# Gate and up thresholds during the seventh output tile, first ternary slabs during the eighth, and no stage barrier for three engines

### What does this kernel compute?

```python
xn = layernorm(x)
s  = layernorm(attention(layernorm(xn) * g_norm) @ Wout) * g_out
# weight_quant(w): scale = mean(|w|) over the whole matrix; clip(round(w / scale), -1, 1) * scale
gate = act_quant(xn) @ weight_quant(w_gate).T
up   = act_quant(xn) @ weight_quant(w_up).T
y    = silu(gate) * up
down = act_quant(fwht(y)) @ weight_quant(w_down).T      # fwht: Walsh-Hadamard over 8192
out  = x + s * silu(down)
```

### What does the change do?

The partition sums of the slab sums are taken one tile earlier (`t == 5`), and the small matmul that spreads them moves ahead of the eighth tile, into the first bank of `pwo[1]`; the eighth tile begins with the other three banks and comes to the first once the thresholds have been read (`m_thr`). VectorE makes the thresholds and scales ahead of the seventh tile's statistics. The two signs and two ternaries of slab 0 are interleaved with the seventh tile's work. TensorE, VectorE and ScalarE still signal the end of stage 0 but no longer wait for the others before stage 1; SyncE and GpSimd do. The buffers `wsg` and `wt` are split in two each and laid out anew; sign and ternary of slab 1 wait for the end of the projection where their buffers share memory with its operands, and slab 0 uses one sign buffer for both halves.

```diff
@@ -195,8 +195,10 @@
         wdk = sbt_top("wdk", [128, NKEEP, D], F32, pw)
         pw.close()
         wd8k = sbt_top("wd8k", [128, NRES, D], F8)
-        wsg = sbt("wsg", [128, 2, D], BF16, fx)
-        wt = sbt("wt", [128, 2, 2, DC, 128], F8, fx)
+        wt0 = sbt("wt0", [128, 2, DC, 128], F8, fx)
+        wsg0 = sbt("wsg0", [128, D], BF16, fx)
+        wsg1 = sbt("wsg1", [128, D], BF16, fx)
+        wt1 = sbt("wt1", [128, 2, DC, 128], F8, fx)
         gs = sbt("gs", [128, 2, S], F32, fx)
         sg = sbt("sg", [128, 2, S], F32, fx)
         yv = sbt("yv", [128, S], F32, fx)
@@ -658,19 +660,22 @@
             for g in range(4):
                 tensor.wait_ge(ld_wo[g], 16)
             for t8 in range(TT):
+                if t8 == TT - 1:
+                    tensor.wait_ge(m_sum, 1)
+                    tensor.wait_ge(w_ev, 4 * (TT - 2))
+                    mm(pwo[1][:, 0:2], ones32[:], wsum[:, 0:2], True, True).then_inc(m_bc, 1)
                 for c in range(DC):
-                    for n in range(4):
+                    for n in (1, 2, 3, 0) if t8 == TT - 1 and c == 0 else range(4):
                         if c == 0 and t8 >= 2:
                             tensor.wait_ge(w_ev, 4 * (t8 - 2) + n + 1)
+                        if t8 == TT - 1 and c == 0 and n == 0:
+                            tensor.wait_ge(m_thr, 1)
                         t = mm(pwo[t8 % 2][:, n * 512:(n + 1) * 512], qhT[:, c, t8 * 128:(t8 + 1) * 128],
                                wout[:, c, n * 512:(n + 1) * 512], c == 0, c == DC - 1)
                 t.then_inc(w_mm, 1)
-            tensor.wait_ge(m_sum, 1)
+            end_stage(tensor)
+
             tensor.wait_ge(w_ev, 4 * (TT - 1))
-            mm(pwo[0][:, 0:2], ones32[:], wsum[:, 0:2], True, True).then_inc(m_bc, 1)
-            end_stage(tensor)
-
-            begin_stage(tensor, 1)
 
             def chain(oc, mi):
                 ps, done = ((pg, g_mm), (pu, u_mm))[mi]
@@ -679,7 +684,7 @@
                     tensor.wait_ge((g_ev, y_rdy)[mi], oc)
                 for c in range(DC):
                     for ns in range(2):
-                        t = mm(ps[:, ns * 512:(ns + 1) * 512], wt[:, oc % 2, mi, c, :],
+                        t = mm(ps[:, ns * 512:(ns + 1) * 512], (wt0, wt1)[oc % 2][:, mi, c, :],
                                iaT[:, c, ns * 512:(ns + 1) * 512], c == 0, c == DC - 1)
                 t.then_inc(done, 1)
 
@@ -687,6 +692,8 @@
                 tensor.wait_ge(y_lo, oc + 1)
                 if oc:
                     tensor.wait_ge(z_lo, oc)
+                else:
+                    tensor.wait_ge(w_ev, 4 * TT)
                 for ns in range(2):
                     cols = slice(ns * 512, (ns + 1) * 512)
                     mm(pz[:, cols], sh128[:], yhi[:, oc % 2, cols], True, False)
@@ -916,9 +923,35 @@
             o_evict(H - 1)
 
 
+            def tern_half(oc, mi):
+                sl = 2 * mi + oc % 2
+                vector.wait_ge(w_sgn, 2 * oc + mi + 1)
+                if oc == 1:
+                    vector.wait_ge(w_mm, TT)
+                if oc >= 2:
+                    vector.wait_ge((g_mm, u_mm)[mi], oc - 1)
+                vector.scalar_tensor_tensor((wt0, wt1)[oc % 2][:, mi, :, :], wraw[:, sl, :], thrB[:, mi:mi + 1],
+                                            (wsg0, wsg1 if oc else wsg0)[mi][:], ALU.is_gt, ALU.min, saturate=False
+                                            ).then_inc(w_q, 1)
+
+            def tern(oc):
+                tern_half(oc, 0)
+                tern_half(oc, 1)
+
+            def gate_up_scales():
+                vector.wait_ge(m_bc, 1)
+                after(vq.at(vector.tensor_scalar(mB[:, 0:2], pwo[1][:, 0:2], 1.0 / (I * D), EPS, ALU.mult, ALU.max)))
+                vector.tensor_scalar_mul(thrB[:, 0:2], mB[:, 0:2], 0.5).then_inc(m_thr, 1)
+                vector.wait_ge(i_ai, TT)
+                vector.tensor_scalar_mul(aivB[:], aivB[:], mB[:, 0:1])
+                after(vq.at(vector.tensor_scalar(amu[:], ainv_all[:], mB[:, 1:2], C_FW, ALU.mult, ALU.mult)))
+                vector.tensor_scalar_mul(amu128[:], amu[:], 128.0)
+
             vector.wait_ge(ld_go, 16)
             for t in range(TT):
                 p = t % 2
+                if t == 6:
+                    gate_up_scales()
                 vector.wait_ge(w_mm, t + 1)
                 for c in range(4):
                     n = vq.at(vector.bn_stats(stats6[:, p, c, :], pwo[p][:, c * 512:(c + 1) * 512]))
@@ -933,32 +966,18 @@
                 after(vq.at(vector.reciprocal(rstd[:, p, 0:1], sqv[:, p, 0:1])))
                 vector.tensor_scalar(nbias[:, p, 0:1], rstd[:, p, 0:1], stats2[:, p, 0:1], -1.0, ALU.mult, ALU.mult
                                      ).then_inc(w_nb, 1)
+                if t == 6:
+                    tern_half(0, 0)
                 vector.wait_ge(w_ev, 4 * (t + 1))
                 vector.tensor_mul(sT[:, p, :], sT[:, p, :], goB[:]).then_inc(n_rdy, 1)
                 if t == 6:
+                    tern_half(0, 1)
+                if t == 5:
                     vector.wait_ge(m_act, act_count[N1 - 1])
                     vector.wait_ge(m_dve, dve_count[N1 - 1])
                     vector.tensor_reduce(wsum[:, 0:2], wabs[:].rearrange("p (w k) -> p w k", w=2), AX.X, ALU.add
                                          ).then_inc(m_sum, 1)
-            vector.wait_ge(m_bc, 1)
-            after(vq.at(vector.tensor_scalar(mB[:, 0:2], pwo[0][:, 0:2], 1.0 / (I * D), EPS, ALU.mult, ALU.max)))
-            vector.tensor_scalar_mul(thrB[:, 0:2], mB[:, 0:2], 0.5)
-            vector.wait_ge(i_ai, TT)
-            vector.tensor_scalar_mul(aivB[:], aivB[:], mB[:, 0:1])
-            after(vq.at(vector.tensor_scalar(amu[:], ainv_all[:], mB[:, 1:2], C_FW, ALU.mult, ALU.mult)))
-            vector.tensor_scalar_mul(amu128[:], amu[:], 128.0)
             end_stage(vector)
-
-            begin_stage(vector, 1)
-
-            def tern(oc):
-                for mi in range(2):
-                    sl = 2 * mi + oc % 2
-                    vector.wait_ge(w_sgn, 2 * oc + mi + 1)
-                    if oc >= 2:
-                        vector.wait_ge((g_mm, u_mm)[mi], oc - 1)
-                    vector.scalar_tensor_tensor(wt[:, oc % 2, mi, :, :], wraw[:, sl, :], thrB[:, mi:mi + 1],
-                                                wsg[:, mi, :], ALU.is_gt, ALU.min, saturate=False).then_inc(w_q, 1)
 
             def y_low(oc):
                 vector.wait_ge(y_hi, oc + 1)
@@ -987,7 +1006,6 @@
                                                     thrB[:, 2:3], wdsg[:, j % 2, :], ALU.is_gt, ALU.min, saturate=False
                                                     ).then_inc(wd_q, 1)
 
-            tern(0)
             for oc in range(AC):
                 b = oc % 2
                 if oc:
@@ -1213,11 +1231,28 @@
                                   ).then_inc(s_exp, 1)
 
 
+            def sign_half(oc, mi):
+                sl = 2 * mi + oc % 2
+                scalar.wait_ge(ld_ring[sl], 16 * (N1 // 4 + oc // 2))
+                if oc or mi:
+                    scalar.wait_ge(w_q, 2 if oc == 1 else 1 if oc == 0 else 2 * (oc - 1) + mi + 1)
+                if oc == 1 and mi == 1:
+                    scalar.wait_ge(w_mm, TT)
+                scalar.activation((wsg0, wsg1 if oc else wsg0)[mi][:], wraw[:, sl, :], AF.Sign, bias=thrB[:, mi:mi + 1]
+                                  ).then_inc(w_sgn, 1)
+
+            def sign(oc):
+                sign_half(oc, 0)
+                sign_half(oc, 1)
+
             scalar.wait_ge(o_tr, H)
             for k in slabs_d(-1):
                 slab_sum(k, dumpD)
             for t in range(TT):
                 p = t % 2
+                if t == 6:
+                    scalar.wait_ge(m_thr, 1)
+                    sign_half(0, 0)
                 scalar.wait_ge(w_var, t + 1)
                 if t >= 2:
                     scalar.wait_ge(w_nb, t - 1)
@@ -1230,18 +1265,9 @@
                                       bias=nbias[:, p, 0:1], scale=rstd[:, p, 0:1]).then_inc(w_ev, 1)
                 for k in slabs_d(t):
                     slab_sum(k, dumpD)
+                if t == 6:
+                    sign_half(0, 1)
             end_stage(scalar)
-
-            begin_stage(scalar, 1)
-
-            def sign(oc):
-                for mi in range(2):
-                    sl = 2 * mi + oc % 2
-                    scalar.wait_ge(ld_ring[sl], 16 * (N1 // 4 + oc // 2))
-                    if oc:
-                        scalar.wait_ge(w_q, 2 * (oc - 1) + mi + 1)
-                    scalar.activation(wsg[:, mi, :], wraw[:, sl, :], AF.Sign, bias=thrB[:, mi:mi + 1]
-                                      ).then_inc(w_sgn, 1)
 
             def y_high(oc):
                 scalar.wait_ge(y_rdy, oc + 1)
@@ -1255,7 +1281,6 @@
                     scalar.wait_ge(st_z1[oc % 2], 16 * (oc // 2))
```

(1 more changed line is left out.)

### What did one profiled run look like?

The page is one execution under the profiler, slowest core; times in us unless marked ns, Lnnn a source line. Parts: engine busy times, 40 slices in busy tenths (PEclk is TensorE's granted clock), DMA queues, the critical chain, the costliest instruction groups (busy, mean ns, idle before and its releaser), DMA issues.

```text
span 2317.7 us, 32440 instructions; the slowest of 8 cores (2304.2 to 2317.7 us)
## 1 busy us (share of the span) xinstructions
PE 2053.5 (89%) x11204; PEld 1014.0 (44%) x11204; DVE 1496.7 (65%) x1448; ACT 1352.4 (58%) x1337; POOL 62.4 (3%) x119
## 2 busy tenths in 40 slices
PE   3446988999899799999999999999965898999995
PEld 2334445666544344444444444444422344444442
DVE  6854556666634566666679888888847566566640
ACT  5756548999865576666657666666634333333320
POOL 0000000000000000000000000000000011111010
PEclk8667998999999899999999999999987999999997
DMA  8998978999776688887759788888839444444311
GB/s 235 258 271 292 247 262 247 281 294 304 257 274 216 245 307 292 298 300 294 287 174 301 260 299 298 298 301 300 303 136 308 129 123 128 127 128 118 100 59 42
DMA packets 147839, 544.39 MB, mean 235 GB/s; under 512 B 11232, under 2 KB 76896, under 8 KB 95328
## 3 DMA queue, kind: packets, MB, share of 16 engines
q1 hardware_dynamic: 137264, 487.80, 62.0%
q0 software_dynamic: 10416, 54.53, 10.0%
HBM read 501.39 MB, written 58.72 MB: 242 GB/s over the span
## 4 chain that ended last, share of the span: by engine, by line
PE 75%; DMA 9%; ACT 6%; DVE 5%; issue 4%; ACTq 0%; DVEq 0%; SPq 0%; POOL 0%; POOLq 0%
PE pg L534 19%; PE pu L534 19%; PE pd L534 17%; PE pwo L534 5%; DMA wraw<-WgT 4%; PE psS L534 4%; ACT attnU L1212 4%; PE pav L534 4%; PE pz L534 2%; PE pzw L534 2%; DMA z1r<-z_scr 2%; PE qp L534 1%; DMA xt<-x_own 1%; PE kvp L534 1%; DMA wkv<-WkvG 1%
## 5 line engine op out<-in xcount | busy, mean ns | idle before, releaser
L534 PE MATMUL pg<-iaT,wt 128*128 128x512 bf16 x2048 | 455.3, 381 | 15.9 <-DVE wt L960 15.9
L534 PE MATMUL pu<-iaT,wt 128*128 128x512 bf16 x2048 | 454.2, 380 | 0.0
L960 DVE SCALAR_TENSOR_TENSOR wt<-wraw,thrB,wsg 128x2048 fp8e4<-128x2048 f32 x128 | 295.3, 2347 | 33.9 <-ACT wsg L1243 33.9
L534 PEld LDWEIGHTS pg<-iaT,wt 128*128 128x128 fp8e4 x2048 | 201.0, 98 | 259.5 <-issue 19.8
L534 PEld LDWEIGHTS pu<-iaT,wt 128*128 128x128 fp8e4 x2048 | 200.7, 98 | 242.7 <-issue 2.2
L1212 ACT ACTIVATE attnU<-psS,ksc 128x1024 bf16<-128x1024 f32 x256 | 263.1, 1112 | 10.2 <-PE psS L534 8.0
L1243 ACT ACTIVATE wsg<-wraw,thrB 128x2048 bf16<-128x2048 f32 x128 | 249.7, 1993 | 9.5 <-POOLq L277 4.3
L534 PE MATMUL pd<-wd,y2T 128*128 128x512 fp8e4 x1024 | 227.8, 380 | 0.0
L1250 ACT CAST yhi<-yv 128x1024 bf16<-128x1024 f32 x64 | 66.9, 1045 | 240.3 <-DVE yv L1016 240.3
L534 PE MATMUL pd<-wd8k,y2T 128*128 128x512 fp8e4 x768 | 177.9, 389 | 14.5 <-ACT sil L1297 11.0
L867 DVE TENSOR_REDUCE wabs<-wraw 128x1 f32<-128x2048 f32 x78 | 175.6, 2277 | 20.9 <-DMA wraw<-WuT 16.7
(11 more groups left out here) (152 smaller groups left out, 2320.4 us busy)
## 6 DMA issues: line engine op xcount, KB each, us to landing
wraw<-WgT SPq DMA_DIRECT2D x126, 1024.0 KB, 10.7
wraw<-WuT SPq DMA_DIRECT2D x126, 1024.0 KB, 9.6
wdraw<-WdT SPq DMA_DIRECT2D x85, 1024.0 KB, 9.6
z_scr<-z1st SPq DMA_DIRECT2D x64, 512.0 KB, 7.4
z1r<-z_scr SPq DMA_DIRECT2D x64, 512.0 KB, 5.4
wraw<-WdT SPq DMA_DIRECT2D x20, 1024.0 KB, 7.9
xt<-x_own SPq DMA_DIRECT2D x8, 1024.0 KB, 7.7
wq<-WqG POOLq DMA_DIRECT2D x4, 2048.0 KB, 20.8
```

Of the source, the lines that this page charges most:

```text
L534: return tensor.matmul(out, w, x, start=start, stop=stop, skip_group_check=skip)
L960: vector.scalar_tensor_tensor(wt[:, oc % 2, mi, :, :], wraw[:, sl, :], thrB[:, mi:mi + 1], wsg[:, mi, :], ALU.is_gt, ALU.min, saturate=Fal ...
```

### What were the times without the change?

| | |
|---|---|
| time, median of 3 runs | 2321.05 us (2317.44 to 2591.71) |
| profiled execution, time / span of its slowest core | 2319.2 us / 2317.7 us |
| spans of the 8 cores | 2304.2 to 2317.7 us |
| busy: TensorE, VectorE, ScalarE | 2053.5 us (89%), 1496.7 us (65%), 1352.4 us (58%) |
| chain that ended last, by engine | PE 75%, DMA 9%, ACT 6%, DVE 5%, issue 4% |
| gate and up chains in that chain | 19% and 19% of the span |
| idle of TensorE just before the gate matmuls | 15.9 us in all, ended by the ternary slab `wt` |
| sign of a slab (ScalarE), mean of 128 | 1993 ns |
| ternary of a slab (VectorE), mean of 128 | 2347 ns |
| granted TensorE clock, mean over the span | 0.942 |

### Did it help?

The edit saved 0.51% of the run time.

The changed kernel takes 2309.6 us (median of 6 runs) where the kernel before, on the same chip, takes 2320.48: a ratio of 0.9949, 95% interval 0.9937 to 0.9961. That is about 11 us (10.9 by the medians, 11.8 by the ratio, 9 to 15 by its interval). The medians in this document hold a few executions that were disturbed; the ratios leave them out.

A forecast was written before the change was run, and what follows sets the result against it. TensorE was taken to bound the kernel; 18.7 - 0.5 - 1.6 - 3.3 = 13.3 us, less 1 for late slabs, gave 2321 - 12 = 2309 us, 8 times in 10 within 2300 to 2318.

The forecast's parts named there:

- What can be won, 15.9 us idle and 2.8 us of slow chain: Boundary from output projection to first gate chain: TensorE's idle time plus its first chain at lower clock, 18.7 us winnable.
- The sum and threshold exchange costs TensorE 0.5 us at the eighth tile: Start of the eighth tile: ScalarE's last absolute sum ends at 734.8, so the exchange costs TensorE about 0.5 us.
- The second gate chain waits 1.6 us for the gate product, behind two ternaries: After the first chains: VectorE's slab 1 ternaries and gate product delay the second gate chain from 763.6 to 765.2, 1.6 us.
- The first Hadamard waits 3.3 us, behind the first down slab's sum: First Hadamard: down slab lands about 767, sum and silu follow, up product's residue ends at 775.4 against 772.1: 3.3 us.
- Lower clock after that wait: After TensorE's stops: returns at the lower clock, named only in the way to the other side; no amount in the sum.
- 1 us for late slabs: Slab loads: 1 us taken off the gain because loads now start beside the running chains and may land late.
- The forecast's rival: Stage 1: loads released only at 760 fall behind, TensorE stops several times at lower clock, 2324 us; no separate chance given.
- the 18.7: Boundary before the first gate chain: 15.9 us of TensorE idle plus 2.8 us of slow chain that can be won.

### Why was the prediction right, and where its terms were off?

The forecast was 2309 us, range 2300 to 2318, no change beyond 2%; measured were 2309.6 against 2320.48 (ratio 0.9949). The main cause of the 11 us: TensorE no longer idles 15.9 us between the output projection and the first gate chain, and no longer starts that chain at the lower clock. It idles 0.36 us there. Both parts of the change are needed for it: with the barrier put back the wait was 10.7 us and the ratio 0.9974; with the barrier gone but the thresholds late it was 14.8 us and the ratio 0.9999 (0.9986 to 1.0012). Unless another core is named, the numbers of single chains and waits below are those of core 5, the slowest in both profiles.

- *What can be won, 15.9 us idle and 2.8 us of slow chain.* Right: both went. The granted clock was 0.50 (the lower level, 1.2 GHz) just after the idle time before, and 1.00 in the same place after. The clock table of the Trainium skill ("Advanced Engine Details and Errata", Clock Domains) has the array's clock gated to 1.2 GHz when it is idle. By that rule a boundary without idle time starts at full clock, and the trace agrees: 9.87 us became 7.07.
- *The sum and threshold exchange costs TensorE 0.5 us at the eighth tile.* Small: from the end of the seventh tile at 737.57 to the first gate chain at 752.42 passed 14.85 us, for 13.8 us of matmuls, so about 1 us.
- *The second gate chain waits 1.6 us for the gate product, behind two ternaries.* Right: 1.66, and 1.62 to 1.66 over the eight cores.
- *The first Hadamard waits 3.3 us, behind the first down slab's sum.* The mechanism was right, the size 1 us small: 4.36 on that core, 2.60 to 5.34 over the eight. The load was put 6.7 us behind its issue, and landed 8.4 us behind it; ScalarE, which had stood 7.46 us for it, began at 771.07 (issue at 762.54). With that sum moved to the next step the wait vanished there.
- *Lower clock after that wait.* The term missing from the sum, although the forecast named it under the ways to a slower kernel: four small matmuls took 1.60 us to the next start for 0.86, the up chain 7.85 for 6.91, 1.7 us together. In 779 to 784 the granted clock was 0.66.
- *1 us for late slabs.* There was no such wait of its own; the late loads show inside the Hadamard's. The forecast's rival, that TensorE stops several times for late loads and everything is given back (2324 us), came true in one stop only: from the third gate chain to the eleventh no core lost time (117.4 us before and after).

The measured terms make 18.7 - 1.0 - 1.7 - 4.4 - 1.7 = 9.9 us at the third gate chain (10.2 by the starts), where 12.3 were forecast. The whole still came out at 11, and part of that is luck: on the core compared, the up chain of step 27 took 8.75 us before and 7.07 after, behind the same wait of 1.85 us, which nothing in the change explains; the rest is within the interval. The kernel before, then the changed one:

```profile
1173.25 0.35 PE L534 MATMUL pm<-wsum,ones 128*128 128x1 f32 x2 [1.85 <-DVE wsum L999]
1173.56 8.75 PE L534 MATMUL pu<-iaT,wt 128*128 128x512 bf16 x32
```

```profile
1165.63 0.35 PE L536 MATMUL pm<-wsum,ones 128*128 128x1 f32 x2 [1.85 <-DVE wsum L1017]
1165.87 7.07 PE L536 MATMUL pu<-iaT,wt 128*128 128x512 bf16 x32
```

So the total was hit more closely than its terms.

Where the other 8 us went was settled by moving work. The changed kernel starts its chains 15 us earlier (core 5's first gate chain 114.0 us after its first projection matmul instead of 129.3) against loads that still begin only when all engines have ended the stage. ScalarE takes the down slabs' sums in order ahead of each silu, and stops for them. With the first down slab's sum moved from step 0 to step 1, the wait left the first Hadamard and came back at the third gate chain and the second Hadamard (ratio 0.9980). With slab 2 loaded early as well, only the second Hadamard waited (0.9949). With slab 2 loaded early and no down sum before step 3, TensorE waits only for the gate product up to step 27, and the stretch from a core's first projection matmul to its last gate matmul (median over the cores) falls to 1049.4 us, from 1053.8 in the changed kernel on the same chip and 1065.8 in the kernel before, a gain of 16.4 us. Of these, 14.8 lie ahead of the third gate chain and count toward the 18.7; the rest is the chain at step 27, slow on 5 cores before and on 1 here. How much of the gain over the changed kernel would come from the early loads alone was not tried.

The order of the loads fits these waits. In the changed kernel SyncE issued first two down slabs, then slab 2's gate and up halves, from 762.54 to 764.87; ScalarE began on the first at 771.07 and on the last at 780.73. The Trainium skill ("DMA: Bandwidth & Descriptors", Queues, rings and completion order) says that each DMA engine takes descriptors in ring order. By that rule the up half could not be there before the down slabs ahead of it had been read, and the trace agrees: the first down slab landed at 770.9, the gate half at 777.4 and the up half at 780.6, in the order of issue, and the next down slab behind them at 783.7.

### What carries over to other kernels?

A barrier and the serial chain behind it are priced together: of 15.9 us of idle time the early thresholds alone removed 5.2, the barrier's removal alone 1.15, and both 15.6; by the total times that was 6 us, nothing that could be told from zero, and 11. When a boundary closes, list what the in-order engines do next and when its loads are *issued*; here the loads that still waited for the old barrier became the next wait, and moving a single consumer passed the wait on. To compare variants run on different chips, use a stretch of the trace between two fixed instructions beside the total: the kernel before had medians of 2315.0 to 2320.5 us on the chips used. Then look at where in the stretch the difference lies: 1.7 us of it came and went here at a place that no variant touched.

### What did the runs show of the hardware that was not expected?

A wait of a few microseconds may or may not lower TensorE's clock. In the changed kernel cores 4 and 6 waited 2.63 and 2.60 us at the first Hadamard and ran the next up chain in 7.07 us; core 1 waited 2.77 us and took 8.76. The same wait of 1.85 us at step 27, in a part that the change does not touch, was followed by an up chain of 8.75 us on core 5 of the kernel before, and by full speed on core 2 of it and on core 5 of the changed kernel; over the eight profiles that chain was slow on 0 to 6 of the 8 cores. When the changed kernel was run again, core 0 waited 3.73 us at the first Hadamard and kept full speed. So a short wait cost its length plus 0 to 2.6 us more in the changed kernel (2.6 on core 3, after 5.34 us at the first Hadamard; 2.9 on one core of a variant), and the second part varies between cores of one execution.
